# The value matmuls of an attention loop as four column tiles of 32 in place of two of 64

## The edit

For each of the two key tiles of an `av` step, each head's 64 value columns are split in two. That makes four matmuls of 128 rows by 32 columns in place of two of 128 by 64; both halves of a head read the same exponentials, which are streamed once for each. The results lie in the same partitions of bank 4. The sums of the exponentials already are four matmuls of 128 by 32. The unused last 1,024 elements of the arena in SBUF are given up; nothing is placed there.

```diff
-    AR = 23552
+    AR = 22528
...
                 for t in range(2):
-                    for h in range(2):
+                    for q in range(4):
                         pe.matmul(
-                            bank(4)[64 * h:64 * (h + 1), :],
-                            v_res(g)[:, 128 * (k + t) + 64 * h:
-                                     128 * (k + t) + 64 * (h + 1)],
-                            prob(2 * j + t, h), start=(k + t == 0),
+                            bank(4)[32 * q:32 * (q + 1), :],
+                            v_res(g)[:, 128 * (k + t) + 32 * q:
+                                     128 * (k + t) + 32 * (q + 1)],
+                            prob(2 * j + t, q // 2), start=(k + t == 0),
                             stop=(k + t == NK - 1))
```

## What the kernel has to compute

```python
q = _apply_rope_subspace(q, DR)
k = _apply_rope_subspace(k, DR)
scale = 1.0 / np.sqrt(DH).astype(np.float32)
scores = jnp.einsum('bhqd,bhkd->bhqk', q, k) * scale
attn = jax.nn.softmax(scores, axis=-1)
out = jnp.einsum('bhqk,bhkd->bhqd', attn, v)
out = out.transpose(0, 2, 1, 3).reshape(b, s, H * DH)
out = out @ w_out.T + residual
```

## The kernel as it stood

| | |
|---|---|
| median of 3 runs | 2599.32 us (2596.83 to 2601.43) |
| the profiled execution, its own time | 2600.17 us |
| span of its slowest core | 2598.2 us |
| TensorE matmuls busy | 2327.0 us (90%), 17104 instructions |
| TensorE weight loads busy | 774.0 us (30%), 17104 instructions |
| ScalarE busy | 2134.0 us (82%) |
| VectorE busy | 1010.2 us (39%) |
| granted TensorE clock, mean of that core | 0.981 of full speed |

### Profiler output for the unedited kernel

The page is one execution under the profiler, slowest core; times in us unless marked ns, Lnnn a source line. Parts: engine busy times, 40 slices in busy tenths (PEclk is TensorE's granted clock), DMA queues, the critical chain, the costliest instruction groups (busy, mean ns, idle before and its releaser), DMA issues.

```text
span 2598.2 us, 48769 instructions; the slowest of 8 cores (2580.7 to 2598.2 us)
## 1 busy us (share of the span) xinstructions
PE 2327.0 (90%) x17104; PEld 774.0 (30%) x17104; DVE 1010.2 (39%) x1689; ACT 2134.0 (82%) x2291; POOL 98.8 (4%) x164
## 2 busy tenths in 40 slices
PE   1776657999999999999999999999999999989996
PEld 0333332333323332323233323333333233322222
DVE  3345552343434344443334433443334444422223
ACT  1333335999999999989899989999999999999992
POOL 0000001000000000000000000000000000000000
PEclk9989999999999999999999999999999999999997
DMA  7224437112312231222122212222122122142333
GB/s 193 90 106 154 150 110 157 56 60 68 82 40 79 68 90 47 73 72 56 64 64 92 66 56 64 76 68 54 51 76 80 40 83 68 36 112 74 96 104 113
DMA packets 131593, 213.68 MB, mean 82 GB/s; under 512 B 23136, under 2 KB 90336, under 8 KB 129312
## 3 DMA queue, kind: packets, MB, share of 16 engines
q1 hardware_dynamic: 99200, 158.88, 19.6%
q0 software_dynamic: 31296, 51.55, 7.2%
q10 hardware_dynamic: 864, 0.14, 0.0%
HBM read 178.73 MB, written 41.42 MB: 85 GB/s over the span
## 4 chain that ended last, share of the span: by engine, by line
PE 57%; ACT 27%; issue 9%; DVE 3%; DMA 2%; ACTq 1%; DVEq 0%; POOL 0%; POOLq 0%
ACT probs L1069 24%; PE ps L628 15%; PE ps L650 13%; PE ps L659 8%; PE ps L565 6%; PE ps L609 4%; PE ps L585 3%; ACT arena L1035 3%; PE ps L724 2%; DMA k<-w_dq_t 2%; PE ps L552 2%; PE ps L668 1%; PE ps L700 1%; PE ps L601 1%; DVE rec_sb L878 1%
## 5 line engine op out<-in xcount | busy, mean ns | idle before, releaser
L1069 ACT ACTIVATE probs<-ps 128x1024 bf16<-128x1024 f32 x2048 | 1979.7, 1026 | 142.8 <-PE ps L630 65.7
L628 PE MATMUL ps<-qt_d,arena 64*128 64x512 bf16 x1024 | 394.3, 385 | 34.5 <-ACT probs L1069 33.4
L628 PE MATMUL ps<-qt_d,k 64*128 64x512 bf16 x1024 | 395.3, 386 | 18.5 <-ACT probs L1069 17.0
L659 PE MATMUL ps<-probs,ones 128*32 128x512 bf16 x4096 | 410.1, 391 | 0.0
L630 PE MATMUL ps<-qt_d,k 64*128 64x512 bf16 x1024 | 396.4, 387 | 0.0
L630 PE MATMUL ps<-qt_d,arena 64*128 64x512 bf16 x1024 | 396.3, 387 | 0.0
L650 PE MATMUL ps<-probs,arena 128*64 128x512 bf16 x2048 | 319.5, 392 | 0.6 <-ACT probs L1069 0.6
L650 PE MATMUL ps<-probs,v 128*64 128x512 bf16 x2048 | 320.0, 392 | 0.0
L818 DVE TENSOR_TENSOR ab_buf<-ps,trig_r 128x512 bf16<-128x512 f32 x160 | 110.4, 690 | 398.9 <-PE ps L585 302.3
L659 PEld LDWEIGHTS ps<-probs,ones 128*32 128x32 bf16 x4096 | 105.0, 93 | 423.7 <-issue 423.7
L1047 ACT ACTIVATE ckv_in<-ps,vecs 128x512 bf16<-128x512 f32 x64 | 44.1, 689 | 184.9 <-PE ps L565 184.9
(11 more groups left out here) (94 smaller groups left out, 1683.0 us busy)
## 6 DMA issues: line engine op xcount, KB each, us to landing
ckv_in<-ckv_h SPq DMA_DIRECT2D x112, 512.0 KB, 3.8
arena<-xb SPq DMA_DIRECT2D x80, 512.0 KB, 6.6
trig_r<-trig SPq DMA_DIRECT2D x128, 256.0 KB, 2.6
ge_h<-arena POOLq DMA_DIRECT2D x64, 256.0 KB, 3.2
k<-ge_h SPq DMA_DIRECT2D x16, 1024.0 KB, 6.0
ckv_h<-ckv_in POOLq DMA_DIRECT2D x16, 512.0 KB, 3.4
out<-arena POOLq DMA_DIRECT2D x16, 512.0 KB, 6.8
xnt_h<-arena POOLq DMA_DIRECT2D x4, 1024.0 KB, 7.9
```

The lines of the kernel that those rows point to most:

```text
L628: pe.matmul(bank(2 * s), k_res(g)[0:64, 128 * k:128 * (k + 1)], qt(g, 0, 64, c), start=True, stop=True)
L659: i = pe.matmul(bank(5)[q:q + 32, :], ones[:, :], prob(2 * j + t, h), start=(k == 0), stop=(k == NK - 2))
L1069: a.activation(probs[:, 1024 * (i % R):1024 * (i % R + 1)], score(i), AF.Exp, scale=0.125).then_inc(SEM[f"s_empty{s}"], 1)
```

## Expected

The prediction took TensorE mostly to set the pace of the attention loop, with ScalarE nearly full too. Of about 110 us saved on TensorE, it took 85 us off 2599: 2514 us, range 2480 to 2580.

## Timing with the edit

Run time went down by 3.5%.

| | before | after |
|---|---|---|
| median time | 2598.75 us (2596.83 to 2601.43) | 2506.82 us (2504.22 to 2508.86, 4 runs) |
| span of the profiled core | 2598.2 us | 2503.2 us |
| first to last exponential starts | 419.6 to 2552.9 us | 418.9 to 2459.9 us |
| matmuls busy | 2327.0 us | 2210.3 us (core 6, see below) |
| ScalarE busy | 2134.0 us | 2118.9 us |

The ratio is 0.9645, 95% interval [0.9628, 0.9662]. Nearly all of the gain lies in the attention loop: from the first to the last start of an exponential it was 2133.3 us and is 2041.0 us, 92.3 us less; the medians differ by 91.9 us and the profiled spans by 95.0 us.

A forecast was written before the change was run, and what follows sets the result against it.

The forecast's parts named there:

- one of these steps per pair of key tiles ordinary: Attention loop, values to sums: no change of tile shape any more, saving 0.10 to 0.11 us per pair of key tiles.
- the 0.55 us before the sums: Value matmuls before the change: one step within the shape and one to the sums, 0.55 us together.
- narrow tiles being quicker in themselves: Main rival in the experiments: 32-column matmuls are quicker in load or stream; half the change gives about 2553 us; no chance stated.
- the smaller arena: Part of the experiments' main rival: the smaller arena helps; no separate size or chance stated.
- two concurrent fours: Eight value matmuls per pair, then the sums: 0.22 + 0.22 + 0.33 = 0.77 us, for 0.88 before.
- The feared way to slower: New 32-column fours may not hide their weight loads: 0.99 us per pair, 2712 us; chance of slower 0.12.
- about 110 us less work: TensorE in the attention loop: 0.10 to 0.11 us saved on each of 1,024 pairs, about 110 us.
- TensorE mostly does: Attention loop pace: 62.1 of 137.9 us that ScalarE idles before 2000 exponentials end with a score matmul.
- 0.97 us per exponential: ScalarE in the attention loop: 2,048 exponentials at 0.97 us take about 85 us less than at 1.01.
- the shrinking waits for scores: ScalarE's waits for scores add some gain, stretches limited by ScalarE or the builders' chain take some away; no size given.
- a weight load that isn't hidden: What a change of tile shape on TensorE looks like, costing about 0.10 us each.

## Looking back

### Why the prediction was right, and where a size was off

**What costs the time.** The prediction read from start times that TensorE passes from one group of matmuls to the next in 0.22 us when their tile shape is the same, and in 0.32 to 0.33 us when it changes, and that the change makes one of these steps per pair of key tiles ordinary. That is the main cause of the fall from 2598.75 to 2506.82 us. The step from the last values to the sums went from 0.31 to 0.21 us in the trace, and a pair from 0.88 to 0.76 us. (The prediction divided the 0.55 us before the sums into 0.22 and 0.33; by the start times it is 0.24 and 0.31, with the same sum.)

The proof is order alone. With the values of one key tile of each pair narrow and those of the other wide, the wide ones first, the kernel has as many shape changes as before and took as long as before (ratio 1.0012, interval 0.9974 to 1.005; 2598.05 us in the profiled execution). With the very same instructions and the wide ones placed between narrow ones, it took 2701.0 and 2713.56 us. And with everything in the 64-column shape, the step from the last values to the sums was 0.21 us (1502.13 to 1502.34), as in the all-narrow kernel. The gain does not come from narrow tiles being quicker in themselves, nor from the smaller arena. The Trainium skill says in "TensorEngine Tiling (Array Packing)", section "Key Properties": "Mode switching requires drain". The trace agrees that a change of shape costs time, 0.10 to 0.11 us wherever two neighbours differ; that it is a drain, and not the first load in the new shape, no run here shows.

**The extra matmuls.** The prediction let the eight value matmuls run as two concurrent fours whose loads are hidden, 0.22 us each. They do: 0.44 us for eight. The feared way to slower, in which each four pays for its loads in the open (0.99 us a pair, 2712 us), did not happen. A time close to it came only when shape changes were put in by order (1.00 us a pair, 2701.0 and 2713.56 us).

**The sum on TensorE.** The prediction expected about 110 us less work. By the timeline it is 0.12 us times 1,024 = 123 us, from rows rounded to 0.01 us. TensorE's busy time fell by 116.7 us, from 2327.0 to 2210.3 us (core 6, whose trace has every matmul). So 110 was a little small.

**Who sets the pace.** The prediction said that TensorE mostly does, from 62.1 of 137.9 us that ScalarE idled before 2,000 exponentials. That is less than half, and thin support by itself. The chain of work that ended last bears it out for the kernel before: 57% TensorE and 27% ScalarE. After, it is 35% and 46%.

**What ScalarE passes on.** The prediction let the loop speed up to 0.97 us per exponential, from 1.01, and took 85 us for it; the product of these rounded figures and 2,048 is 82 us. From 1000 to 1500 us the time of one did become 0.97 us. Over the whole loop, which also has slower stretches, it went from 1.04 to 1.00 us, and the loop became 92.3 us shorter. On ScalarE's side these are 77.8 us less idle time before the exponentials (142.8 to 65.0) and 14.7 us less busy time (1979.7 to 1965.0). The 7 us between 85 and 92 are the term that was sized low: the prediction named the shrinking waits for scores but gave them nothing net.

Not all of TensorE's 116.7 us arrived. The span of core 6 is 95.3 us shorter than that of the core profiled before, so 21.4 us came back as idle time of TensorE. Of these 14.9 us are longer waits for exponentials (50.4 to 65.3); the rest is not traced to a cause. The other direction looks alike. With the wide tiles between, a pair took 0.12 us more, 123 us in all; TensorE's waits for exponentials shrank by 18.0 us (50.4 to 32.4), and the span of the exponentials grew by 100.7 us (2133.3 to 2234.0). With all in the wide shape a pair took 0.11 us more, 113 us in all; the waits shrank by 17.7 us, and the span of the exponentials grew by 86.3 us. In both, the sum comes out 4 to 9 us above what was measured.

**What the 0.10 us is.** The prediction said that it looks like a weight load that isn't hidden. That is not shown. With one column of ones loaded and used in place of 32, the load's record fell from 93 to 79 ns, the matmul's from 389 to 377 ns, and the time by 0.45% (interval 0.25 to 0.64%), about what 14 ns in each of 960 pairs give. So some 12 to 14 ns of the step depend on the number of columns, in the load or in the matmul, and 0.09 us stay at one column. A fixed latency of the load and a drain of the array would both look like this; which it is stays open.

### What to carry to other kernels

Where TensorE sets the pace, read the start-to-start steps of neighbouring matmul groups, not their busy time: a step that is longer only where the tile shape changes can be saved by giving neighbours one shape, even at twice the number of instructions, or by ordering groups so that like stands beside like. Do not split or merge tiles by halves: here a mixed form saved nothing, and in the wrong order it cost about 100 us, more than the full change gains. Before counting on the sum, look how close the next engine is: here TensorE had about 117 us less to do, and the kernel became 92 us faster.

Before comparing idle times of two traces, compare the number of matmuls with the number of weight loads in each. In the profiled core after, 287 matmul records are missing, and TensorE's wait for exponentials reads 85.9 us; on a core with all of them it reads 65.3 us. Within the kernel before the same wait reads 50.4 us on the profiled core and 63.4 us on core 0, which lacks 226 records.

### What the runs showed of the hardware that was not expected

- The recorded duration of a weight load depends little on its width: 79 ns for one column, 93 ns for 32, 106 to 110 ns for 64, and 92 ns for the 128 columns of the scores' loads, which have 64 rows (group of TensorE's loads from 1000 to 2000 us, in the kernel after):

```profile
L628 PEld LDWEIGHTS ps<-qt_d,arena 64*128 64x128 bf16 x512 | 47.3, 92 | 198.3 <-issue 191.3
```

- Eight matmuls of 32 columns went through in the time in which four of 64 did with sums of the same shape behind them, 0.44 and 0.45 us for two key tiles, although each half of a head streams the same exponentials again: 4,096 more matmuls and as many loads cost nothing that a row shows.
- One order of the same instructions took 2701.0 us and the other 2598.05 us, 4%, with equal work, equal bytes (213.95 MB) and a mean clock of 0.982 granted in both.
